# The first stage of an attention reordered: the first batch's keys and queries ahead, their rests on VectorE, other projections, modulation and stacks in the first two steps

## The chip, the cores and the metric

The kernel runs on 1 core of a Trainium2 chip. The metric is the device time of one execution in microseconds (us). The engines are TensorE (PE in the rows; PEld its weight loads), VectorE (DVE), ScalarE (ACT), GpSimd (POOL) and SyncE (SP), which issues nearly all DMAs. They run their own instruction lists in order and meet through semaphores.

## The reference

Two layers of a transformer with adaptive normalisation, on 4 sequences of 256 tokens with 512 features. Layer 0 is what the change touches. From a condition vector c (4 x 512) six modulations come: `silu(c) @ wmod`, as shift, scale and gate of the attention and of the feed-forward. Then

```
h = layernorm(x) * (1 + scale) + shift
q, k, v = h @ wq, h @ wk, h @ wv        # 32 query heads, 8 key/value heads of 16
x = x + gate * (softmax(q k^T / 4, causal) v) @ wo
```

Behind it come a mixture of 16 experts (2 chosen per token) with a shared expert, and layer 1: a linear attention with a memory matrix, and a dense feed-forward of 1376. The change leaves all of that alone.

## The kernel before

Tokens lie in 8 tiles of 128 (`t`); a batch `c` is two of them, `j` = 0, 1. Products of full precision are made of three matmuls on parts (`three`): each operand is split into a rounded `hi` part (a ScalarE copy to fp32r) and the rest, `lo` = whole - `hi`, made by GpSimd or VectorE (`rest_of_...`, or a `tensor_tensor` with `subtract`). So every operand has three steps: it lands or is computed, is split, and its rest is made; the projection needs both.

`modulation(at)` makes one of the six modulations on TensorE (four matmuls; the gates, at = 2 and 5, in another shape that accumulates), `take_row(at)` copies it out of PSUM on ScalarE, `turn_row(at)` turns it by features with a small matmul, and `mod_columns` (VectorE) stores it as columns; `make_gate` forms the gates instead, with four small VectorE operations on 4 partitions. `norm_stats`, `ln_root` (GpSimd) and `norm_batch` make the normalised x, `turn_batch` transposes it, and `modulate_batch` (VectorE) and `modulate_rest` (ScalarE) apply scale and shift to a half each.

`project_kv(c, j)` and `project_q(c, j, part)` make keys and values, and queries, of a tile; `take_projected_kv` and `take_projected_q` copy them out as `k_parts`, `q_parts` (hi) and `k_whole`, `q_whole`, and `rest_of_k` and `rest_of_q` (GpSimd) add the rests. There is one `q_whole` and one `k_whole`, so a tile's copies wait for the rest of the tile before. `stack_k` and `stack_q(c, iblk, m)` turn them by matmuls into operands with 64 rows (hi and lo parts stacked), which `take_k` and `take_q` copy out; a query block `iblk` is the tile j = iblk.

The attention is a loop of 48 units u, 12 to a batch (`n = u % 12`). Of unit u: `score` on TensorE, `scores_max` on VectorE, `exponentials` on ScalarE, in the next unit `turn_scores` (TensorE) and `take_probs` (VectorE; one slot on ScalarE at the end), and two units later `weigh`, with the values. In between the engines' lists hold the next batch's preparation at units fixed by tables (`PROJECT_KV`, `STACK_Q`, ...). For batch 0 all preparation stands ahead of the loop. The order of each engine's list is written out by hand, so an instruction that waits holds back all behind it.

In units 0 and 1 the lists hold besides: `modulation(4)` and `(5)`, `turn_row(4)`, the rests of the gate weights (`gw_parts`, line 1348) and `make_gate(0, 1)`, all needed later. GpSimd runs `sum_group(h)` (lines 685 and 687), which adds up layer 1's weights, two a batch, in the places that modulations left in `wmod`; each is loaded as soon as `mod_mm` says that modulation(4) or (5) is done (line 527), and stands ahead of GpSimd's `rest_of_batch` of the next batch (line 679).

## Time and profile before

| | |
|---|---|
| time, 3 runs | 828.03 us median (827.25 to 831.82) |
| profiled execution | 827.67 us, span 825.9 us |
| busy share of the span | TensorE 90%, VectorE 51%, ScalarE 47%, GpSimd 46% |
| granted TensorE clock, mean | 0.971 |
| attention loop | first score at 52.32 us |

Times in rows are us from the start of the span. In a timeline row the columns are the start, the length of the merged piece, the engine, line and operation, what is written and read, the count, and in brackets how long the engine had been idle and what ended that. Ends of matmuls are modelled, and two that follow each other overlap in the rows; so starts tell the rate. In the window rows PEclk is the granted clock of TensorE as a share of 2.4 GHz.

### The profile page before, as it was taken

The page shows a single profiled execution, that of the slowest core. Times are in us where ns is not written, and L with a number is a line of the kernel's source. Part 1 is how long each engine was busy: PE and PEld are TensorE (multiplying, and loading weights), DVE is VectorE, ACT ScalarE, POOL GpSimd, SP SyncE. Part 2 cuts the span into 40 slices and gives each one's busy share as a digit, 9 for nine tenths or more (in the row PEclk, how much of TensorE's full clock was granted, in tenths as well). Part 3 has the DMA queues.
Part 4 walks back from the last instruction along what each step waited for, and adds up shares of the span by engine and source line. Part 5 has one row for each costly group of instructions (what it writes and reads, how often), then busy time and mean ns, then how long its engine had stood idle before and what let it go on. Part 6 is the DMA issues. An engine that isn't in the chain of part 4 may idle for free.

```text
span 825.9 us, 12463 instructions
## 1 busy us (share of the span) xinstructions
PE 746.9 (90%) x4378; PEld 575.4 (70%) x4378; DVE 420.9 (51%) x796; ACT 391.4 (47%) x997; POOL 378.8 (46%) x293
## 2 busy tenths in 40 slices
PE   4687999999879999899999994899999999999996
PEld 2445777868657778776666632778888778887885
DVE  2517677676775847622111129796986642122013
ACT  2356797897891445123444433345445333242421
POOL 2424141513230465432222147867677567665652
PEclk9978999999999999899999997799999999999999
DMA  8334130020401334259956764542223212324221
GB/s 353 133 105 131 48 113 18 23 106 2 155 1 61 119 115 191 85 192 346 384 179 210 244 243 147 160 144 77 77 89 115 77 69 85 115 77 166 76 90 52
DMA packets 35244, 106.81 MB, mean 129 GB/s; under 512 B 5024, under 2 KB 6048, under 8 KB 31472
## 3 DMA queue, kind: packets, MB, share of 16 engines
q1 hardware_dynamic: 24656, 81.37, 27.7%
q0 software_dynamic: 3760, 12.32, 5.1%
q10 hardware_dynamic: 6768, 12.32, 4.0%
q8 instruction: 37, 0.61, 0.3%
q14 instruction: 23, 0.19, 0.1%
HBM read 89.45 MB, written 16.55 MB: 128 GB/s over the span
## 4 chain that ended last, share of the span: by engine, by line
PE 41%; DVE 6%; POOL 4%; issue 2%; ACT 1%; DMA 0%; POOLq 0%; DVEq 0%; ACTq 0%
PE ps L1706 10%; PE ps L1708 9%; PE ps L1707 9%; PE ps L2106 7%; PE ps L2120 3%; PE ps L2094 1%; POOL pair_row L807 1%; PE ps L2199 1%; DVE wmod L1640 1%; POOL w_lo L702 1%; DVE x L1645 1%; DVE xn L1370 1%; POOL act_lo L737 1%; DVE x L1377 1%; PE ps L1962 1%
## 5 line engine op out<-in xcount | busy, mean ns | idle before, releaser
L1706 PE MATMUL ps<-act_hi,w_hi 128*128 128x512 f32 x304 | 121.8, 401 | 7.5 <-POOL act_lo L737 3.6
L1708 PE MATMUL ps<-act_hi,w_lo 128*128 128x512 f32 x304 | 119.5, 393 | 0.0
L1707 PE MATMUL ps<-act_lo,w_hi 128*128 128x512 f32 x304 | 119.5, 393 | 0.0
L975 ACT ACTIVATE probs<-ps,less_max 128x128 f32<-128x128 f32 (+1 forms) x256 | 105.2, 451 | 19.9 <-DVE less_max L1307 19.3
L702 POOL TENSOR_TENSOR w_lo<-w_in,w_hi 128x1024 fp32r<-128x1024 f32 (+1 forms) x46 | 98.0, 2130 | 27.6 <-ACT w_hi L857 27.5
L743 POOL TENSOR_TENSOR inner_lo<-inner,inner_hi 128x512 fp32r<-128x512 f32 x46 | 61.0, 1325 | 102.8 <-ACT inner_hi L1075 102.7
L1307 DVE TENSOR_REDUCE less_max<-ps 128x2 f32<-128x512 f32 (+1 forms) x96 | 61.9, 686 | 61.4 <-PE ps L1828 61.4
L1075 ACT ACTIVATE inner_hi<-inner 128x512 fp32r<-128x512 f32 x46 | 28.9, 628 | 132.2 <-PE ps L1708 80.5
L1706 PE MATMUL ps<-w_hi,inner_hi 128*128 128x512 f32 x184 | 75.1, 408 | 5.1 <-POOL inner_lo L743 2.5
L1423 DVE SCALAR_TENSOR_TENSOR inner<-ps,scales,silu 128x512 f32<-128x512 f32 x22 | 16.5, 750 | 117.1 <-PE ps L1708 95.5
L1708 PE MATMUL ps<-w_hi,inner_lo 128*128 128x512 f32 x184 | 73.0, 397 | 0.0
L1706 PEld LDWEIGHTS ps<-act_hi,w_hi 128*128 128x128 f32 x304 | 57.9, 190 | 21.5 <-issue 7.7
L1707 PE MATMUL ps<-w_lo,inner_hi 128*128 128x512 f32 x184 | 72.9, 396 | 0.0
L2106 PE MATMUL ps<-w_expert,h_row 128*128 x248 | 61.2, 390 | 6.3 <-issue 3.0
L1708 PEld LDWEIGHTS ps<-act_hi,w_lo 128*128 128x128 f32 x304 | 57.8, 190 | 12.4
L1707 PEld LDWEIGHTS ps<-act_lo,w_hi 128*128 128x128 f32 x304 | 58.0, 191 | 11.5
L781 POOL DMA_INDIRECT h<-h_rows,slot_tok x31 | 30.3, 978 | 75.3 <-PE ps L2094 74.2
L708 POOL TENSOR_TENSOR w_lo<-w_in,w_hi 128x512 fp32r<-128x512 f32 x46 | 60.9, 1323 | 6.1 <-ACT w_hi L864 6.1
L975 ACT ACTIVATION_READ_ACCUMULATOR probs<-ps,less_max 128x1 f32 x256 | 60.7, 237 | 0.0
L2106 PEld LDWEIGHTS ps<-w_expert,h_row 128*128 128x128 f32 x248 | 45.0, 190 | 18.9 <-issue 14.1
L1317 DVE COPY probsT<-ps 128x512 f32<-128x512 f32 x88 | 56.7, 682 | 0.2 <-PE ps L1840 0.2
L1840 PE MATMUL ps<-ident,probs 128*128 128x128 f32 x384 | 51.9, 277 | 2.2 <-ACT probs L975 2.1
(222 smaller groups left out, 1470.5 us busy)
## 6 DMA issues: line engine op xcount, KB each, us to landing
w_expert<-in_experts SPq DMA_DIRECT2D x16, 768.0 KB, 7.4
w_in<-in_dense SPq DMA_DIRECT2D x22, 512.0 KB, 3.6
wmod<-in_wmod SPq DMA_DIRECT2D x8, 1024.0 KB, 9.2
wmod<-in_heads_wo SPq DMA_DIRECT2D x8, 1024.0 KB, 4.8
slot_rows<-xn ACTq DMA_DIRECT2D x31, 256.0 KB, 4.0
w_in<-in_dense SPq DMA_DIRECT2D x22, 256.0 KB, 2.6
w_in<-in_shared SPq DMA_DIRECT2D x8, 512.0 KB, 5.0
gates<-gates_d SPq DMA_DIRECT2D x4, 1024.0 KB, 4.9
```

The lines of the kernel that those rows point to most:

```text
L702: g.tensor_tensor(w_lo[:, r, 0:used], w_in[:, r, 0:used], w_hi[:, r, 0:used].bitcast(FP), ALU.subtract).then_inc(up_lo, 1)
L708: g.tensor_tensor(w_lo[:, r, W_UP:W_ALL], w_in[:, r, W_UP:W_ALL], w_hi[:, r, W_UP:W_ALL].bitcast(FP), ALU.subtract).then_inc(down_lo, 1)
L743: g.tensor_tensor(inner_lo[:, r], inner[:, r], inner_hi[:, r].bitcast(FP), ALU.subtract).then_inc(inner_lo_done, 1)
L781: g.indirect_dma_start(out=x_slot[r], out_offset=None, in_=d["h_rows"][:, :], in_offset=bass.IndirectOffsetOnAxis(ap=slot_tok[:, s:s + 1], ...
L975: ins = a_.activation(probs[:, slot, cols], ps[:, slot, cols], ACT.Exp, bias=less_max[:, slot, p:p + 1], accum_out=prob_sums[:, sum_of(u % ...
L1307: v.tensor_reduce(less_max[:, slot, 0:heads], ps[:, slot, :].rearrange("p (h s) -> p h s", h=heads), AX.X, ALU.max, negate=True).then_inc( ...
L1317: v.tensor_copy(probsT[:, slot, :], ps[:, slot, :]).then_inc(probs_taken[i], 1)
L1706: t_.matmul(out, w[0], xs[0], start=first, stop=False)
L1707: t_.matmul(out, w[0], xs[1], start=False, stop=False)
L1708: return t_.matmul(out, w[1], xs[0], start=False, stop=last)
L1840: ins = t_.transpose(ps[:, slot, at * P:(at + 1) * P], probs[:, slot, c:c + P], ident[:])
L2106: ins = t_.matmul(ps[:, 2 + s % 2, 0:2 * P], xT_slot[s % 2][:, k * P:(k + 1) * P], w_expert[:, at, k * 2 * P:(k + 1) * 2 * P], start=k == ...
```

## The change

The input transfers are cut differently: x comes as tiles 0 and 1, the other six later; the key and value part of `wqkv` comes ahead of the query part. On TensorE `turn_row(0)` stands ahead of `modulation(1)`; eight matmuls that write nothing used later run before the projections; K/V of both tiles are projected one after the other (the second into bank 7), then Q of the first tile only; before the loop only `modulation(2)` and the first of eight `stack_q` are left. Q of the second tile, modulations 3 to 5 and the other stacks go into units 0 and 1. The first batch's rests go from GpSimd to VectorE (`first_lo`), those of the query part of `wqkv` and of `wo` are separate, and `wo`'s is made in unit 0, ahead of `take_probs(0)`, since `wo_in` now shares its room with `probsT`. `norm_stats` and `ln_root` go by batch instead of by four tiles; those of batches 2 and 3 stand in units 1 and 2 on VectorE, and behind `sum_group(0)` and `(1)` on GpSimd. The core of the diff:

```diff
-MOD_BANK = (0, 1, 2, 3, 6, 7, 0, 1, 4, 5, 0, 1)
+MOD_BANK = (0, 1, 6, 7, 6, 7, 0, 1, 4, 5, 0, 1)
 UNITS = 3 * NKV // 2
...
+def kv_bank(c, j):
+    return 7 if (c, j) == (0, 1) else 5
...
         k_whole = sb("k_whole", [P, NKV, HD], FP, early)
         loading = ExitStack()
         wqkv_in = sb("wqkv_in", [P, KC, QKV], FP, loading)
...
         loading.close()
...
+        loading = ExitStack()
+        wo_in = sb("wo_in", [P, KC, D], FP, loading)
+        loading.close()
...
             for l in range(2):
                 sp.dma_start(cond[:, l], d["cond"][l]).then_inc(small_in, 16)
             sp.dma_start(wmod[:, 0], d["wmod"][0, 0]).then_inc(wmod_in[0], 16)
-            sp.dma_start(x[:, 0:TH], d["x"][:, 0:TH]).then_inc(x_in[0], 16)
+            sp.dma_start(x[:, 0:2], d["x"][:, 0:2]).then_inc(x_in[0], 16)
             sp.dma_start(wmod[:, 1], d["wmod"][0, 1]).then_inc(wmod_in[1], 16)
-            sp.dma_start(wqkv_in[:], d["wqkv"]).then_inc(wqkv_arrived, 16)
-            sp.dma_start(x[:, TH:NT], d["x"][:, TH:NT]).then_inc(x_in[1], 16)
+            sp.dma_start(wqkv_in[:, :, D:QKV], d["wqkv"][:, :, D:QKV]).then_inc(wkv_arrived, 16)
+            sp.dma_start(wqkv_in[:, :, 0:D], d["wqkv"][:, :, 0:D]).then_inc(wq_arrived, 16)
             def load_mod(at):
...
+            sp.dma_start(x[:, 2:NT], d["x"][:, 2:NT]).then_inc(x_in[1], 16)
...
-                    if c == 0:
-                        rest_of_q(c, j)
-                if c == 0:
-                    ln_root(1)
-                else:
+                if c >= 1:
+                    rest_of_batch(c)
+                    for j in range(2):
+                        rest_of_k(c, j)
                     for j in range(2):
                         rest_of_q(c, j)
                 for h in range(2 * c, 2 * c + 2):
                     sum_group(h)
+                    if c == 0:
+                        ln_root(2 + h)
             def root(v):
...
             take_row(0)
             take_row(1)
-            act.wait_ge(wqkv_arrived, 16)
-            a_.activation(wqkv_hi[:], wqkv_in[:], ACT.Copy).then_inc(wqkv_hi_done, 1)
+            act.wait_ge(wkv_arrived, 16)
+            a_.activation(wqkv_hi[:, :, D:QKV], wqkv_in[:, :, D:QKV], ACT.Copy).then_inc(wqkv_hi_done, 1)
             act.wait_ge(mod_cols, 2)
             modulate_rest(0)
             split_batch(0)
-            act.wait_ge(wo_arrived, 16)
-            a_.activation(wo_hi[:], wo_in[:], ACT.Copy).then_inc(wqkv_hi_done, 1)
+            act.wait_ge(wq_arrived, 16)
+            a_.activation(wqkv_hi[:, :, 0:D], wqkv_in[:, :, 0:D], ACT.Copy).then_inc(wqkv_hi_done, 1)
+            act.wait_ge(const_ready, 1)
             for j in range(2):
                 take_projected_kv(0, j)
-                take_projected_q(0, j)
-                take_row(2 + j)
-            act.wait_ge(const_ready, 1)
-            act.wait_ge(wqkv_lo_done, 2)
+            take_projected_q(0, 0)
             for part in range(2):
                 take_k(0, part)
-            for m in range(4):
-                take_q(0, 0, m)
-            for m in range(2):
-                take_q(0, 1, m)
-            act.wait_ge(late_in, 4 * 16)
-            a_.activation(gw_parts[:, :, 0:E], gw[:], ACT.Copy).then_inc(gw_split, 1)
+            take_row(2)
+            act.wait_ge(wqkv_lo_done, 2)
+            take_q(0, 0, 0)
             def exponentials(u, i):
...
                 if u >= 1 and by_scalar(u - 1):
                     take_probs(u - 1, 1)
+                if u == 0:
+                    take_projected_q(0, 1)
                 exponentials(u, 1)
                 if u == 0:
+                    take_q(0, 0, 1)
+                    take_row(3)
+                    take_q(0, 0, 2)
+                    take_q(0, 0, 3)
+                    act.wait_ge(wo_arrived, 16)
+                    a_.activation(wo_hi[:], wo_in[:], ACT.Copy).then_inc(wqkv_hi_done, 1)
+                if u == 1:
                     take_row(4)
+                    for m in range(2):
+                        take_q(0, 1, m)
                     take_row(5)
+                    for m in range(2, 4):
+                        take_q(0, 1, m)
+                    act.wait_ge(late_in, 4 * 16)
+                    a_.activation(gw_parts[:, :, 0:E], gw[:], ACT.Copy).then_inc(gw_split, 1)
             if by_scalar(B * UNITS - 1):
                 take_probs(B * UNITS - 1, 1)
...
                 ins.then_inc(h32_done, 1)
+            def first_lo(done, lo, whole, hi):
+                v.tensor_tensor(lo, whole, hi, ALU.subtract).then_inc(done, 1)
+            def rest_of_first_q(j):
+                dve.wait_ge(q_taken, j + 1)
+                first_lo(q_lo_done, q_parts[:, j, :, 1::2, :], q_whole[:].unsqueeze(2).to_broadcast([P, NH, 2, HD]),
+                         q_parts[:, j, :, 0::2, :].bitcast(FP))
+            def rest_of_first_k(j):
+                dve.wait_ge(kv_taken, j + 1)
+                first_lo(k_lo_done, k_parts[:, j, :, 2:4, :], k_whole[:].unsqueeze(2).to_broadcast([P, NKV, 2, HD]),
+                         k_parts[:, j, :, 0:2, :].bitcast(FP))
             norm_stats(0)
+            dve.wait_ge(ln_rstd, 1)
+            norm_batch(0)
             mod_columns(0, 0)
             mod_columns(0, 1)
             dve.wait_ge(mod_cols, 2)
-            dve.wait_ge(ln_rstd, 1)
-            norm_batch(0)
             modulate_batch(0)
             dve.wait_ge(wqkv_hi_done, 1)
-            v.tensor_tensor(wqkv_lo[:], wqkv_in[:], wqkv_hi[:].bitcast(FP), ALU.subtract).then_inc(wqkv_lo_done, 1)
+            first_lo(wqkv_lo_done, wqkv_lo[:, :, D:QKV], wqkv_in[:, :, D:QKV], wqkv_hi[:, :, D:QKV].bitcast(FP))
+            dve.wait_ge(act_hi_done, 1)
+            first_lo(act_lo_done, act_lo[:, :, 0:S], h32[:, 0], act_hi[:, :, 0:S].bitcast(FP))
+            dve.wait_ge(wqkv_hi_done, 2)
+            first_lo(wqkv_lo_done, wqkv_lo[:, :, 0:D], wqkv_in[:, :, 0:D], wqkv_hi[:, :, 0:D].bitcast(FP))
+            for j in range(2):
+                rest_of_first_k(j)
+            rest_of_first_q(0)
             norm_stats(1)
-            dve.wait_ge(wqkv_hi_done, 2)
-            v.tensor_tensor(wo_lo[:], wo_in[:], wo_hi[:].bitcast(FP), ALU.subtract).then_inc(wqkv_lo_done, 1)
             make_gate(0, 0)
-            dve.wait_ge(wqkv_lo_done, 2)
-            mod_columns(0, 3)
-            dve.wait_ge(ln_rstd, 2)
             def scores_max(u):
...
                 scores_max(u)
+                if u == 0:
+                    rest_of_first_q(1)
+                    mod_columns(0, 3)
+                    dve.wait_ge(ln_rstd, 2)
+                    norm_batch(1)
+                    dve.wait_ge(wqkv_hi_done, 3)
+                    first_lo(wqkv_lo_done, wo_lo[:], wo_in[:], wo_hi[:].bitcast(FP))
+                    dve.wait_ge(wqkv_lo_done, 3)
                 if u >= 1:
                     take_probs(u - 1)
...
+                if u in (1, 2):
+                    norm_stats(u + 1)
                 if b + 2 < B and n == TURN_XN + 4:
+                    dve.wait_ge(ln_rstd, b + 3)
                     norm_batch(b + 2)
...
                 tokens = slice(c * S + j * P, c * S + (j + 1) * P)
                 pe.wait_ge(act_lo_done, c + 1)
-                if j == 1:
+                if j == 0:
+                    pe.wait_ge(h32_rest, c + 1)
+                elif c >= 1:
                     pe.wait_ge(kv_taken, 2 * c + 1)
-                else:
-                    pe.wait_ge(h32_rest, c + 1)
                 for k in range(KC):
-                    ins = three(ps[:, 5, 0:QKV - D], (act_hi[:, k, tokens], act_lo[:, k, tokens]),
+                    ins = three(ps[:, kv_bank(c, j), 0:QKV - D], (act_hi[:, k, tokens], act_lo[:, k, tokens]),
                                 (wqkv_hi[:, k, D:QKV], wqkv_lo[:, k, D:QKV]), k == 0, k == KC - 1)
...
-            turn_batch(0)
             pe.wait_ge(const_bf, 1)
+            for _ in range(8):
+                t_.matmul(ps[:, 7, :].rearrange("p (h s) -> p h s", s=P), ident_bf[:],
+                          ident_bf[:].unsqueeze(1).to_broadcast([P, REP, P]), start=True, stop=True)
             pe.wait_ge(wqkv_lo_done, 1)
             for j in range(2):
                 project_kv(0, j)
-                project_q(0, j, 0)
-                project_q(0, j, 1)
-                modulation(2 + j)
-            stack_k(0, 0)
-            stack_k(0, 1)
-            turn_row(3)
-            for m in range(4):
-                stack_q(0, 0, m)
-            for m in range(2):
-                stack_q(0, 1, m)
-            pe.wait_ge(row_ev, 4)
-            pe.wait_ge(mod_cols, 3)
+            pe.wait_ge(wqkv_lo_done, 2)
+            for part in range(2):
+                project_q(0, 0, part)
+            for part in range(2):
+                stack_k(0, part)
+            modulation(2)
+            stack_q(0, 0, 0)
             for u in range(B * UNITS):
                 b, n = u // UNITS, u % UNITS
...
                 if u == 0:
+                    for part in range(2):
+                        project_q(0, 1, part)
+                    stack_q(0, 0, 1)
+                    pe.wait_ge(k_ev, 2)
+                    modulation(3)
+                    stack_q(0, 0, 2)
+                    turn_row(3)
+                    stack_q(0, 0, 3)
+                if u == 1:
+                    pe.wait_ge(row_ev, 3)
                     modulation(4)
+                    for m in range(2):
+                        stack_q(0, 1, m)
+                    pe.wait_ge(mod_cols, 3)
                     modulation(5)
-                if u == 1:
+                    for m in range(2, 4):
+                        stack_q(0, 1, m)
                     turn_row(4)
                 if u == 2:
```

## Rows read from the trace of the kernel before

**Rows 1.** Windows: busy us (and instructions) of each engine, then granted clock, DMA share, GB/s

```profile
50.00:55.00 5.00, 4.55 (x22) 3.05 (x26) 0.99 (x2) 3.19 (x6) 0.00 (x0) 0.50 0.00 0
...
82.00:212.00 130.00, 126.59 (x1272) 99.59 (x1271) 92.63 (x172) 108.05 (x410) 45.10 (x26) 1.00 0.15 52
```

**Rows 2.** Timeline of TensorE's matmuls, from the start to unit 4

```profile
7.08 1.94 PE L1721 MATMUL ps<-wmod,silu_c 128*32 128x512 f32 x8 [7.08 <-DMA wmod<-in_wmod]
...
13.91 3.58 PE L1737 MATMUL ps<-tile_sum,mod_row 128*128 128x4 f32 x16
18.79 1.97 PE L1748 MATMUL ps<-ident,xn 128*128 128x128 f32 x8 [1.30 <-DVE xn L1273]
27.54 0.55 PE L1706 MATMUL ps<-wqkv_hi,act_hi 128*128 128x256 f32 x1 [6.78 <-POOL act_lo L679]
...
33.63 3.62 PE L1718 MATMUL ps<-wmod,silu_c 128*32 128x512 f32 x8
37.18 0.39 PE L1706 MATMUL ps<-wqkv_hi,act_hi 128*128 128x256 f32 x1
...
41.60 1.06 PE L1721 MATMUL ps<-wmod,silu_c 128*32 128x512 f32 x8
...
52.32 1.11 PE L1825 MATMUL ps<-k_stack,q_stack 64*128 64x128 f32 x8
...
56.04 4.89 PE L1718 MATMUL ps<-wmod,silu_c 128*32 128x512 f32 x8
...
80.82 0.39 PE L1706 MATMUL ps<-wqkv_hi,act_hi 128*128 128x256 f32 x1
```

**Rows 3.** Timeline of VectorE

```profile
9.54 2.47 DVE L1262 BATCH_NORM_STATS2 stats<-x 128x6 f32<-128x512 f32 x4 [4.35 <-DMA x<-in_x]
...
20.80 1.00 DVE L1282 TENSOR_SCALAR h<-ps,modc 128x256 f32<-128x256 f32 x2 [2.06 <-PE ps L1748]
21.71 3.35 DVE L1294 TENSOR_TENSOR wqkv_lo<-wqkv_in,wqkv_hi 128x3072 fp32r<-128x3072 f32 x1
...
37.90 0.42 DVE L1250 TENSOR_SCALAR h<-mod_row 4x512 f32<-4x512 f32 x1 [7.72 <-ACT mod_row L885]
...
39.52 0.68 DVE L1254 SCALAR_TENSOR_TENSOR gate_row<-h,gate_row 4x512 f32<-4x512 f32 x1
...
66.11 2.73 DVE L1252 SCALAR_TENSOR_TENSOR gate_row<-h,mod_row 4x512 f32<-4x512 f32 x1
...
71.00 1.29 DVE L1307 TENSOR_REDUCE less_max<-ps 128x4 f32<-128x512 f32 x2
...
75.28 1.29 DVE L1307 TENSOR_REDUCE less_max<-ps 128x4 f32<-128x512 f32 x2 [0.89 <-PE ps L1828]
```

**Rows 4.** Timeline of ScalarE; 54.74 is the first of unit 0's eight exponentials, 57.49 what follows them

```profile
21.96 1.06 ACT L890 ACTIVATE act_hi<-h 128x1024 fp32r<-128x1024 f32 x1
25.71 1.91 ACT L948 ACTIVATE wo_hi<-wo_in 128x2048 fp32r<-128x2048 f32 x1 [2.69 <-DMA wo_in<-in_wo]
...
47.84 1.09 ACT L930 ACTIVATE q_stack<-ps 128x512 fp32r<-128x512 f32 x2 [0.82 <-PE ps L1793]
...
54.74 0.37 ACT L975 ACTIVATE probs<-ps,less_max 128x128 f32<-128x128 f32 x1 [0.27 <-DVE less_max L1307]
...
57.49 0.63 ACT L885 ACTIVATE mod_row<-ps 128x512 f32<-128x512 f32 x1
```

**Rows 5.** Timeline of GpSimd

```profile
12.80 1.04 POOL L675 TENSOR_TENSOR rstd<-var_eps,minus_half 128x4 f32<-128x4 f32 x1
23.09 4.19 POOL L679 TENSOR_TENSOR act_lo<-h,act_hi 128x1024 fp32r<-128x1024 f32 x1 [9.25 <-ACT act_hi L890]
...
65.73 2.57 POOL L685 TENSOR_TENSOR wmod<-wmod 128x1024 f32<-128x1024 f32 x1 [0.70 <-DMA wmod<-in_heads_wo]
...
75.64 2.35 POOL L679 TENSOR_TENSOR act_lo<-h,act_hi 128x1024 fp32r<-128x1024 f32 x1 [5.67 <-ACT act_hi L890]
```

**Rows 6.** DMA issues: line, engine, count, KB each, median us from issue to landing

```profile
wmod<-in_heads_wo SPq DMA_DIRECT2D x8, 1024.0 KB, 4.8
```

More of the change, by code:

```diff
@@ L1015, in _ @@
                         at = STACK_Q[iblk][m]
-                        if at == 0 and n == 1:
+                        if at == 0 and n == 1 and b >= 1:
                             take_q(b, iblk, m)
@@ L1255, in make_gate, with norm_stats @@
                 dve.wait_ge(gate_row_done, 2 * l + w + 1)
-            def norm_stats(n):
-                tiles = half_tiles(n % 2)
-                dve.wait_ge(x_in[n % 2], 16)
-                for j, t in enumerate(tiles):
-                    v.bn_stats(stats[:, j, :], x[:, t, :]).then_inc(ln_tmp, 1)
-                dve.wait_ge(ln_tmp, TH * (n + 1))
-                for j, t in enumerate(tiles):
-                    ins = v.bn_aggr(mv0[:, t, :], stats[:, j, :])
+            def norm_stats(c):
+                dve.wait_ge(x_in[min(c, 1)], 16)
+                at = 2 * (c % 2)
+                for j in range(2):
+                    v.bn_stats(stats[:, at + j, :], x[:, 2 * c + j, :]).then_inc(ln_tmp, 1)
+                dve.wait_ge(ln_tmp, 2 * (c + 1))
+                for j in range(2):
+                    ins = v.bn_aggr(mv0[:, 2 * c + j, :], stats[:, at + j, :])
                 ins.then_inc(ln_stats, 1)
-                dve.wait_ge(ln_stats, n + 1)
+                dve.wait_ge(ln_stats, c + 1)
             def norm_batch(c):
@@ L1799, in stack_k @@
                     pe.wait_ge(kv_taken, 2 * c + 2)
-                else:
+                elif c >= 1:
                     pe.wait_ge(k_ev, 2 * c + 1)
@@ L1806, in stack_k @@
                         at = a * S + j * P
-                        ins = t_.matmul(ps[:, 5, at:at + P], both, ident_r[:], start=True, stop=True)
+                        ins = t_.matmul(ps[:, kv_bank(c, part), at:at + P], both, ident_r[:], start=True, stop=True)
                 ins.then_inc(k_turned, 1)
@@ L1884, in _ @@
             modulation(0)
+            turn_row(0)
             modulation(1)
-            turn_row(0)
+            turn_batch(0)
             turn_row(1)
-            turn_batch(0)
             pe.wait_ge(const_bf, 1)
+            for _ in range(8):
+                t_.matmul(ps[:, 7, :].rearrange("p (h s) -> p h s", s=P), ident_bf[:],
+                          ident_bf[:].unsqueeze(1).to_broadcast([P, REP, P]), start=True, stop=True)
             pe.wait_ge(wqkv_lo_done, 1)
@@ L1939, in _ @@
                     for m in range(4):
-                        if n == 0 == STACK_Q[iblk][m]:
+                        if n == 0 == STACK_Q[iblk][m] and b >= 1:
                             stack_q(b, iblk, m)
```

33 lines of the change are left out of this document (16 added, 17 removed).

## The prediction

> **What bounds the kernel now.** I read four views in this order. The table of windows shows TensorE at work nearly all the time from 82 us to 212 us, with a granted clock of 1.00 [rows 1]: there the attention is bound by TensorE, so whatever makes it start earlier moves the end by as much, and the later loads are all released by semaphores of this program, so they move along. Before 82 us TensorE is not the bound: the timeline shows it waiting 6.78 us for the rests that GpSimd and VectorE make (first projection at 27.54), and the first score at 52.32 [rows 2]. VectorE's timeline gives the serial list between unit 0 and unit 2 [rows 3], ScalarE's the evictions, splits and exponentials [rows 4], GpSimd's the rest of the first batch [rows 5]. "Unit" is one step u of the loop. My anchor is VectorE's maxima of unit 2, at 71.00 before [rows 3]: behind them both kernels do nearly the same.
>
> **From the start to the first score.** The first modulation is still released by its weights at 7.08, ends 9.02, and its eviction takes 0.60 (as any 128x512 copy on ScalarE). x, 1 MB, landed 2.46 later at 9.54 [rows 2, 3]. Cut to 0.5 MB it lands at 8.3, and wmod 1 (1 MB) at 10.8, before TensorE is ready for it, since turn_row(0) now stands ahead: 9.83 to 11.6 (half of the 3.58 of two). Modulation 1 ends 13.55, turn_batch(0) (1.97) at 15.5, turn_row(1) at 17.25; its eviction at 14.2 is in time [rows 2]. xn is made by 12.3: x at 8.3, 1.23 for two statistics (half of the 2.47 of four), root 1.35 (1.04 and a small one ahead [rows 5]), 1.0 for two norms (like the modulation, 1024 elements), so it is hidden. Modulating h: 17.5 to 18.5, against 20.80 to 21.80 [rows 3]. Gain so far 3.3 us.
> Rests, all now on VectorE: 3072 elements took 3.35 us, 1.09 per 1024 with 0.08 fixed [rows 3]. K/V weights 18.4 to 19.55; ScalarE splits h 18.6 to 19.66 (1.06) and Wq until 21.5 (1.91 for 2048) [rows 4]; act_lo 19.7 to 20.87; Wq's rest 21.55 to 23.8. In the old order act_lo took GpSimd 4.19 and ended 27.28 [rows 5]. GpSimd ran against wqkv_lo: alone the same instruction takes 2.35 [rows 5], and 25.06 (end of wqkv_lo) plus 2.2 is 27.28.
> By the Trainium skill ("SBUF — State Buffer", Who interferes with whom) VectorE with two SBUF inputs and a GpSimd instruction that reads SBUF exclude one another, the later waiting out the other. The trace agrees, with 4.19 against 2.35.
> TensorE: K/V of both tiles from 21.1, 1.5 us each at full rate, to 24.1. (37.18 to 41.60 is K/V and Q of a tile, 4.42 for twelve matmuls of 256 columns and twelve of 512: 1.5 and 2.9 [rows 2].) They go into two banks with no wait between them. I take the full rate because the new eight matmuls fill the 3.6 us before; half rate adds up to 1.2. Q of tile 0 takes 2.9: 24.1 to 27.0. ScalarE turns it over in 1.5 (1.02 for 1024 elements like the split, 0.49 more for 512) [rows 4], to 28.5; the K tiles are taken and their rests made (0.35 to 0.7 each on VectorE, by the slope) inside Wq's and Q's time; Q's rest on VectorE 1.17. stack_k twice to 27.95; their copies end 29.55. Now modulation(2), the gate, stands in TensorE's list ahead of stack_q: 3.62 us [rows 2], 27.9 to 31.5. It costs about 1.7 us beyond the 29.7 at which q's rest is ready. stack_q, its copy and the handovers 1.4 (0.82 that ScalarE waits for a stack, and 0.60 [rows 4]): first score at 32.85, against 52.32: 19.5 us earlier. Wq (14.5 landed), the rest of x (23) and Wo (25.7, the sum of bytes being the same as before [rows 4]) are all in time. Smaller pieces of wqkv could slow its transfer; bounds 0 and 1 us, hidden in both.
>
> **From the first score to unit 2.** Here it gives much back, as work moved in has to be done one after the other:
> - maxima of unit 0 wait for make_gate (2.3 us behind the row taken at 32.15, from its first 0.42 to its last 0.68 [rows 3]): 34.5. Four exponentials 1.4 (half of 54.74 to 57.49 [rows 4]), to 36.6.
> - Q of tile 1 on TensorE 33.9 to 36.9, its two copies to 38.4, four exponentials to 39.8, take_q to 40.35, take_row(3) to 40.85, turn_row(3), stack_q(0,0,3), its take: 43.1 at full rate. turn_row costs between 1.0 and 1.95; TensorE is idle before it, so I add 0.45, the middle.
> - Wo's split on ScalarE 1.91, its rest on VectorE 2.25: 47.3. VectorE does this ahead of the maxima of unit 1, though the score of unit 1 is there at 43.7, so this is a new stall of 3.6 us. It ends at 47.3; two maxima 1.29; the eight exponentials of unit 1 (2.75) end 50.75.
> - take_row(4), two take_q, take_row(5), two take_q, gw: 6 copies at 0.49 apart and 0.25: 54.0. TensorE has modulation(5) done at 50.4 (from 46.8, behind score 1, turn_scores, modulation(4) 1.06 [rows 2] and two stacks); needed at 52.25. Its weights are asked for at 38 and take 5 [rows 6].
> - VectorE waits for gw: 54.05, the four small ones some 0.35, make_gate 2.3. Before, the last three of its four operations took 4.9 (66.11 to 71.00) instead of the 1.9 of 38.3 to 40.2; the one of 0.68 took 2.73 beside GpSimd's sum of 65.73 to 68.30 [rows 3, 5]. sum_group(0) now runs 50.7 to 54.4 (asked for at 45.7, 5 us to land [rows 6], 2.35 and 1.3) and sum_group(1) cannot start before VectorE's norm_stats(2), which stands behind the gate. norm_stats(2) adds 1.5: maxima of unit 2 at 58.3.
> 71.00 - 58.3 = 12.7 us. Off that, norm_stats(3) in unit 2 puts 1.45 in VectorE's list where it had 0.89 idle [rows 3], and the score of unit 4 comes 0.35 later; and the 0.45 from above. Gain 12.7 - 0.35 - 0.45 = 11.9.
> GpSimd's act_lo for batch 1: norm_stats(3) ends 4.95 behind the anchor, root 1.35, rest 2.35 [rows 5]: 8.7 behind it, needed by project_kv 9.8 behind it (80.82 - 71.00) plus 0.35 [rows 2, 3, 5]. Hidden by 1.4 us.
> **Sum.** Span 825.9 - 11.9 = 814.0; the profiled execution took 827.67, 1.77 outside its span, so 815.8; the median of the runs, 828.03, stands 0.36 above it: 816.1.
>
> **Rivals.**
> (a) The clock falls in the stretch from 37 to 44, where TensorE has only small pieces between waits. For it: before, after the stacks with waits, the granted clock was 0.50 (1.2 GHz) in 50 to 55 [rows 1], and modulation(5) took 4.89 instead of 3.62 [rows 2]. Against it: Q projection and modulation(3) lie within. Then turn_scores, modulation(4), stacks and modulation(5) end at about 54.5 instead of 50.4, take_row(5) starts 2.3 later, and the rest follows: 818.5.
> The Trainium skill ("TensorE: Matmul & The Clock Gate", Part 1) has the array run at half clock after idleness and at full clock after sustained work; by it this rival holds if those pieces count as idle.
> (b) GpSimd becomes the wait: the chain sum_group(0), root, sum_group(1), root, act_lo has 1.4 us of slack. A collision like the one above (4.19 for 2.35) costs 1.84, or sum_group(0) slips into make_gate (up to 2). Against it: in its way VectorE mostly reads PSUM. 817.5 to 819.
> (c) The gain is absorbed before TensorE's stretch, by some wait that I have at nothing: 826 to 828. For it: of the 19.5 us at the first score only 12.7 are left at unit 2, so more could go the same way. Against it: TensorE's full windows.
> (d) Slower: with the loop of batch 0 entered differently, the clock stays at half in 82 to 107 us of before, where TensorE is the bound. 25 us of full-rate work would take up to 25 more: 829 to 841. It decides from 12 us of such work on. Against: 1.00 over the whole of 82 to 212 us before [rows 1].
> **Numbers.** Forecast 0.62 (own range 813.5 to 818), (a) 0.18, (b) 0.10, (c) 0.04, (d) 0.02, a start earlier than I have (early turn_row at full rate, 0.9 each) 0.04: 813. Range 812.5 to 820.5. About 0.5% (4 us) is what a measurement of this kernel can tell from no change. Faster 0.94, within 0.03 (most of c), slower 0.03 (d and part of c).
>
> **What would show it.** First K/V matmul near 21.1, first score near 32.9, maxima of unit 0 near 34.5 and of unit 1 near 47.3 behind Wo's rest, six copies and gw behind unit 1's exponentials, maxima of unit 2 near 58.3, project_kv of batch 1 near 69, all later windows as before but 12 us sooner. Wrong if modulation(5) takes over 4 us, if make_gate(0,1) is over 3 us, if project_kv is released by act_lo, or if the distance from unit 4 to the end is not that of before.

## The result, and the profile after

The changed kernel takes 816.77 us (median of 4 executions, 816.37 to 822.24), the kernel before 829.64 (4, 827.25 to 831.82): a ratio of 0.9862, 95% interval 0.9818 to 0.9907. A second measurement gave 819.84 (4, 816.04 to 821.59) against 829.07 (7) and 0.9905 (0.9877 to 0.9933). So it is faster in both, by 12.9 us in the first and 9.2 in the second, though by less than 2%; the forecast was 816.1, which the second measurement misses by 3.7. The profiled execution took 816.95, with a span of 815.4 against 825.9.

TensorE's timeline of the changed kernel; the rows answer to [rows 2]. L1763 and L1766 are modulations, L1782 is turn_row, L1937 the eight unused matmuls (the filler), L1751 begins a projection, L1870 a unit's score, L1885 is turn_scores:

```profile
9.75 1.86 PE L1782 MATMUL ps<-tile_sum,mod_row 128*128 128x4 f32 x8 [0.71 <-ACT mod_row L895]
...
16.74 3.57 PE L1937 MATMUL ps<-ident_bf 128*128 128x512 bf16 x8
20.66 0.36 PE L1751 MATMUL ps<-wqkv_hi,act_hi 128*128 128x256 f32 x1 [0.35 <-issue]
...
23.57 0.42 PE L1751 MATMUL ps<-wqkv_hi,act_hi 128*128 128x512 f32 x1
...
27.32 3.62 PE L1763 MATMUL ps<-wmod,silu_c 128*32 128x512 f32 x8
...
32.37 0.66 PE L1870 MATMUL ps<-k_stack,q_stack 64*128 64x128 f32 x8 [0.84 <-ACT q_stack L941]
...
40.33 1.52 PE L1782 MATMUL ps<-tile_sum,mod_row 128*128 128x4 f32 x8 [1.65 <-ACT mod_row L895]
...
44.60 1.92 PE L1885 MATMUL ps<-ident,probs 128*128 128x128 f32 x8
46.45 1.59 PE L1766 MATMUL ps<-wmod,silu_c 128*32 128x512 f32 x8
...
49.01 3.62 PE L1763 MATMUL ps<-wmod,silu_c 128*32 128x512 f32 x8
...
63.12 1.12 PE L1870 MATMUL ps<-k_stack,q_stack 64*128 64x128 f32 x8 [5.00 <-DVE probsT L1352]
...
70.28 0.39 PE L1751 MATMUL ps<-wqkv_hi,act_hi 128*128 128x256 f32 x1
```

The first projection comes at 20.66 instead of 27.54, the first score at 32.37 instead of 52.32. Of these 20 us half is gone by the second batch's K/V, 70.28 against 80.82. From there to the end of the span it is 745.1 us in both kernels: nothing more is won or lost in the profiled executions.

VectorE's timeline, against [rows 3]:

```profile
19.34 1.23 DVE L1307 TENSOR_TENSOR act_lo<-h,act_hi 128x1024 fp32r<-128x1024 f32 x1
21.14 2.29 DVE L1307 TENSOR_TENSOR wqkv_lo<-wqkv_in,wqkv_hi 128x2048 fp32r<-128x2048 f32 x1 [0.58 <-ACT wqkv_hi L959]
...
45.26 2.29 DVE L1307 TENSOR_TENSOR wo_lo<-wo_in,wo_hi 128x2048 fp32r<-128x2048 f32 x1 [2.30 <-ACT wo_hi L1055]
47.59 1.29 DVE L1342 TENSOR_REDUCE less_max<-ps 128x4 f32<-128x512 f32 x2
48.80 1.28 DVE L1352 COPY probsT<-ps 128x512 f32<-128x512 f32 x2
54.52 0.94 DVE L1390 TENSOR_TENSOR gw_parts<-gw,gw_parts 128x64 fp32r<-128x64 f32 x1 [4.44 <-ACT gw_parts L1064]
...
55.61 1.42 DVE L1271 TENSOR_SCALAR h<-mod_row 4x512 f32<-4x512 f32 x1
...
60.54 1.29 DVE L1342 TENSOR_REDUCE less_max<-ps 128x4 f32<-128x512 f32 x2
```

Here are unit 1's maxima behind Wo's rest, then 4.44 us of waiting for ScalarE's last copy (gw), then the gate, and unit 2's maxima at 60.54. The gw rest takes 0.94 (0.23 in the run "sums behind") and the gate's first operation 1.42 (0.42 in [rows 3]). ScalarE's timeline has the copy of modulation(5)'s row, which follows the stacks' copies without idle time, and gw's copy:

```profile
52.67 0.59 ACT L895 ACTIVATE mod_row<-ps 32x512 f32<-32x512 f32 x1
...
54.23 0.26 ACT L1064 ACTIVATE gw_parts<-gw 128x64 fp32r<-128x64 f32 x1
```

GpSimd's timeline tells why those two took so long, and what it had left ahead of project_kv (its act_lo ends 68.80, needed at 70.28):

```profile
53.02 2.36 POOL L694 TENSOR_TENSOR wmod<-wmod 128x1024 f32<-128x1024 f32 x1 [20.89 <-DMA wmod<-in_heads_wo]
55.45 1.30 POOL L696 TENSOR_TENSOR wmod<-wmod 128x512 f32<-128x512 f32 x1
...
66.43 2.37 POOL L688 TENSOR_TENSOR act_lo<-h,act_hi 128x1024 fp32r<-128x1024 f32 x1
```

The windows of the changed kernel show the clock down between the first score and unit 4, and 1.00 behind it, as before [rows 1]:

```profile
32.40:60.50 28.10, 23.77 (x142) 15.63 (x142) 15.67 (x26) 16.58 (x49) 3.65 (x2) 0.88 0.43 152
60.50:70.30 9.80, 7.08 (x49) 4.54 (x49) 8.84 (x18) 7.99 (x37) 7.71 (x7) 0.65 0.56 182
70.30:200.00 129.70, 126.25 (x1270) 99.50 (x1266) 93.50 (x173) 107.80 (x408) 43.81 (x25) 1.00 0.15 50
```

### The profile page after: what moved, and what is told of

Read it like the earlier page. It is cut to its first block, busy times and chain, and to the rows that moved or that the text cites. A ratio compares the mean times of both kernels' runs of the same rounds, so it can differ in the third digit from the quotient of the medians.

```text
span 815.4 us, 12488 instructions
## 1 busy us (share of the span) xinstructions
PE 746.4 (92%) x4386; PEld 574.8 (70%) x4386; DVE 423.8 (52%) x802; ACT 391.3 (48%) x998; POOL 368.8 (45%) x292
## 4 chain that ended last, share of the span: by engine, by line
PE 41%; DVE 7%; POOL 4%; issue 2%; ACT 1%; DMA 0%; POOLq 0%; DVEq 0%; ACTq 0%
PE ps L1751 9%; PE ps L1753 9%; PE ps L1752 9%; PE ps L2165 7%; PE ps L2179 3%; PE ps L2153 1%; POOL pair_row L817 1%; PE ps L2258 1%; DVE wmod L1685 1%; POOL w_lo L711 1%; DVE x L1690 1%; DVE xn L1415 1%; POOL act_lo L747 1%; DVE x L1422 1%; PE ps L2021 1%
## 5 line engine op out<-in xcount | busy, mean ns | idle before, releaser
L1751 PE MATMUL ps<-act_hi,w_hi 128*128 128x512 f32 x304 | 121.4, 399 | 7.7 <-POOL act_lo L747 3.8
L1751 PE MATMUL ps<-w_hi,inner_hi 128*128 128x512 f32 x184 | 74.8, 406 | 5.2 <-POOL inner_lo L753 2.5
L1751 PEld LDWEIGHTS ps<-act_hi,w_hi 128*128 128x128 f32 x304 | 57.9, 190 | 21.8 <-issue 7.9
L1885 PE MATMUL ps<-ident,probs 128*128 128x128 f32 x384 | 52.8, 280 | 2.2 <-ACT probs L981 2.1
```

What stands on the lines that cost most here:

```text
L1751: t_.matmul(out, w[0], xs[0], start=first, stop=False)
L1885: ins = t_.transpose(ps[:, slot, at * P:(at + 1) * P], probs[:, slot, c:c + P], ident[:])
```

## The experiments

Seven runs are one profiled execution each of a variant of the changed kernel, two more tried versions that might beat it, and three timed these two and the changed kernel. With the same front the first K/V matmul comes anywhere from 19.51 to 20.73 (last section), so stages are compared from the first score where that matters, and the front itself from VectorE's modulation of h, which starts at 17.13 in the changed kernel.

| run | first K/V | first score | maxima unit 1 | maxima unit 2 | K/V batch 1 | router | first expert | span |
|---|---|---|---|---|---|---|---|---|
| before | 27.54 | 52.32 | 62.91 | 71.00 | 80.82 | 311.7 | 366.2 | 825.9 |
| changed | 20.66 | 32.37 | 47.59 | 60.54 | 70.28 | 301.2 | 355.8 | 815.4 |
| no filler | 21.11 | 35.38 | 50.45 | 63.57 | 73.33 | 304.3 | 358.9 | 818.4 |
| rests on GpSimd | 21.83 | 33.51 | 49.10 | 61.48 | 71.22 | 302.1 | 358.3 | 821.6 |
| weights whole | 22.42 | 36.68 | 51.80 | 64.74 | 74.55 | 305.5 | 359.8 | 818.9 |
| all ahead | 20.68 | 42.45 | 52.13 | 59.14 | 69.12 | 300.1 | 354.6 | 813.7 |
| sums behind | 19.80 | 31.51 | 47.10 | 58.06 | 68.02 | 298.9 | 353.4 | 812.5 |
| Wo early | 20.61 | 32.33 | 44.74 | 60.49 | 70.23 | 301.2 | 357.4 | 820.5 |
| gate late | 19.51 | 31.22 | 45.54 | 54.27 | 65.73 | 296.6 | 352.5 | 812.0 |
| four edits | 20.67 | 32.38 | 44.04 | 54.83 | 66.21 | 297.7 | 352.1 | 811.3 |
| all ahead, edits | 20.73 | 43.42 | 49.35 | 53.43 | 64.40 | 296.1 | 351.7 | 813.8 |

(Starts in us, from the timelines; "router" is VectorE's first MAX8 of the logits.)

**No filler.** The eight unused matmuls are left out.

```diff
-            for _ in range(8):
-                t_.matmul(ps[:, 7, :]..., ident_bf[:], ident_bf[:]..., start=True, stop=True)
```

> The changed kernel without the eight unused matmuls ahead of the first projection; all else the same. Theory A (they hold TensorE's rate at full for the K/V projections): without them the 24 K/V matmuls go at 0.213 us apart instead of 0.118, so the first Q matmul comes at about 25.8 us instead of 23.57, the first score at 34.6 instead of 32.37, and the span is about 2 us longer (817.5 against 815.4). Rival B (the turns and the modulation before them have the array at full rate anyway): K/V matmuls 0.118 apart, first score within 0.3 us of 32.4, span 815.4.

The first score comes at 35.38, the span is 3.0 us longer. From the first K/V matmul to the first Q matmul it takes 5.26 us (21.11 to 26.37), 0.219 for each of 24, against 2.91 with the filler: the half rate, 1.2 GHz. Theory A, and its price was undersized: 3.0 instead of 2, or 2.7 without the 0.27 by which this execution modulated h late (17.40).

**Rests on GpSimd.** act_lo and the rests of k and q of batch 0 go back.

```diff
             ln_root(0)
+            rest_of_batch(0)
+            for j in range(2):
+                rest_of_k(0, j)
+            rest_of_q(0, 0)
             ln_root(1)
+            rest_of_q(0, 1)
...
-            first_lo(act_lo_done, act_lo[:, :, 0:S], h32[:, 0], act_hi[:, :, 0:S].bitcast(FP))
```

> The changed kernel with act_lo, k and q rests of the first batch back on GpSimd; those of the weights stay on VectorE. Theory A (the gain at the front is from the order and the cut loads; the rests on VectorE save only about 1 us on the path, as GpSimd no longer runs beside a 3.35 us subtraction): act_lo starts at 19.35 and takes 2.35, Wq's rest on VectorE waits for it and ends about 24.0 instead of 23.43, q's rest (2.36) hides behind modulation(2). First score at 33 to 33.5 instead of 32.37, span at most 1 us longer. Rival B (the move to VectorE is what brings the gain): act_lo takes about 4.2 as before, first K/V matmul at about 23.7, first score 35 or later, span 818 or more.

Theory A. GpSimd's timeline of this run shows act_lo undisturbed, and q's rest behind modulation(2):

```profile
19.37 2.35 POOL L688 TENSOR_TENSOR act_lo<-h,act_hi 128x1024 fp32r<-128x1024 f32 x1 [8.44 <-ACT act_hi L905]
...
29.32 2.37 POOL L700 TENSOR_TENSOR q_parts<-q_whole,q_parts 128x1024 fp32r<-128x1024 f32 x1 [2.57 <-ACT q_whole L926]
```

h is modulated at 17.13 as in the changed kernel; the first score is 1.14 later, batch 1's K/V 0.94 later. So the move to VectorE is worth 1 us. (The span is 6.2 longer, of which 5.3 arise behind 302 us; see the last section.)

**Weights whole.** wqkv is split, and its rest made, in one piece ahead of act_lo.

```diff
-            first_lo(wqkv_lo_done, wqkv_lo[:, :, D:QKV], wqkv_in[:, :, D:QKV], wqkv_hi[:, :, D:QKV].bitcast(FP))
+            v.tensor_tensor(wqkv_lo[:], wqkv_in[:], wqkv_hi[:].bitcast(FP), ALU.subtract).then_inc(wqkv_lo_done, 2)
```

> The changed kernel with wqkv split on ScalarE and its rest made on VectorE in one piece each, ahead of act_lo, as before; the loads stay in two pieces. Theory A (cutting the weights is what lets act_lo and so the first projection come early): wqkv's rest ends at about 21.4, act_lo at 22.6, first K/V matmul at 22.8 instead of 20.66, Q follows without a wait at 25.7 instead of 23.57, first score at 34.5 and project_kv of batch 1 at 72.4 instead of 32.37 and 70.28. Rival B (it ends on Q's rest either way, 23.4 in one order, 22.6 in the other, and modulation(2) takes it up): first score less than 1 us later.

VectorE's timeline of this run:

```profile
17.83 3.36 DVE L1326 TENSOR_TENSOR wqkv_lo<-wqkv_in,wqkv_hi 128x3072 fp32r<-128x3072 f32 x1 [0.83 <-ACT wqkv_hi L955]
21.10 1.22 DVE L1306 TENSOR_TENSOR act_lo<-h,act_hi 128x1024 fp32r<-128x1024 f32 x1
```

First K/V at 22.42 and the first score 4.3 us later, where theory A had 22.8 and 2.1. But this execution modulated h at 16.00, 1.13 earlier than the changed kernel's. The run "gate late" below has the changed kernel's front and started like this one (h at 15.98, the filler at 15.59 against 15.61), so it is the fair partner: its first K/V came at 19.51, 2.9 us sooner, and its first score at 31.22, 5.5 us sooner. Of these 5.5, 2.9 are the order and 2.4 are the clock again: TensorE was idle 4.92 us between the filler and the first K/V matmul, and the 24 of them took 5.26 us instead of 2.82. So theory A, with both its size and the clock missed; the cut is the largest piece found. The clock's part is the same rate that the filler holds, so the two prices do not add up, and whether a longer filler would save it without the cut was not tested.

**All ahead.** The front stays; Q of the second tile, modulations 2 and 3 and six of eight stacks stand ahead of the loop, modulations 4 and 5 in unit 0, as before. Wo's split and rest and gw's split go ahead of the loop with them. On TensorE:

```diff
+            for j in range(2):
+                project_q(0, j, 0)
+                project_q(0, j, 1)
+                modulation(2 + j)
             for part in range(2):
                 stack_k(0, part)
-            modulation(2)
-            stack_q(0, 0, 0)
+            turn_row(3)
+            for m in range(4):
+                stack_q(0, 0, m)
+            for m in range(2):
+                stack_q(0, 1, m)
```

> The changed kernel with the front as it is up to Q of the first tile, but Q of the second tile, modulations 2 and 3, all of k and six of the eight stacks ahead of the loop again, as in the kernel before. Theory A (the front gives 7 us, spreading the rest over units 0 and 1 another 3): first score at about 45, unit 2's maxima at about 63.5, span 818.5. Rival B (the front alone gives all, since the moved work is done serially in either place): maxima of unit 2 at 60 to 61, span 815 to 816. Rival C (most is from the spreading): span 822 or more.

The first score is 10.1 us later, unit 2's maxima 1.40 earlier and batch 1's K/V 1.16 earlier than in the changed kernel; the span is 1.7 shorter. Rival B, and a little beyond: the front gives all of the gain, and spreading the rest over units 0 and 1 gives nothing on the path. Theory A had credited it with 3. The 1.4 us by which the changed kernel is even later are not the spread work itself. VectorE's timeline of this run, to be held against 54.52 and 55.61 above:

```profile
54.53 0.54 DVE L1381 TENSOR_TENSOR gw_parts<-gw,gw_parts 128x64 fp32r<-128x64 f32 x1
...
55.23 0.40 DVE L1263 TENSOR_SCALAR h<-mod_row 4x512 f32<-4x512 f32 x1
```

Both kernels reach gw's rest at the same 54.5 us. Here GpSimd's weight sum had begun at 51.28 instead of 53.02, since modulation(4) stands in unit 0, so it was out of the way of the gate: 0.40 and 1.02 us less in the two operations, all of the 1.4. The chains that reach 54.5 differ, though: in the changed kernel it is ScalarE's copies, here TensorE's modulations 4 and 5 ahead of unit 1's score (51.11). In "all ahead" the first score is 9.9 us ahead of before, and batch 1's K/V 11.7.

**Sums behind.** GpSimd's sum_group(0) and (1) follow the rest of batch 1, between the rests of k; the two roots that stood behind them go ahead.

```diff
-                for h in range(2 * c, 2 * c + 2):
-                    sum_group(h)
-                    if c == 0:
-                        ln_root(2 + h)
+                if c == 0:
+                    ln_root(2)
+                    ln_root(3)
+                    continue
...
+                    if c == 1:
+                        sum_group(j)
                     rest_of_k(c, j)
```

> The changed kernel with GpSimd's sum_group(0) and (1) moved behind rest_of_batch(1), between the rests of k, and root(2), root(3) ahead. Theory A (the 2.2 us by which unit 2's maxima came later than forecast are the collision of sum_group(0) with VectorE's gw rest, 0.94 instead of 0.22, and the gate's first operation, 1.42 instead of 0.41, plus half a us of other things): unit 2's maxima at 58.8 instead of 60.54, project_kv of batch 1 at 68.6 instead of 70.28, span 813.7. Rival B (TensorE or ScalarE is as late there): maxima earlier, but project_kv and the span move by less than 0.5 us.

VectorE's timeline of this run, the same two operations as above:

```profile
53.77 0.23 DVE L1394 TENSOR_TENSOR gw_parts<-gw,gw_parts 128x64 fp32r<-128x64 f32 x1 [4.19 <-ACT gw_parts L1068]
...
54.15 0.40 DVE L1275 TENSOR_SCALAR h<-mod_row 4x512 f32<-4x512 f32 x1
```

0.94 became 0.23 and 1.42 became 0.40. This run began 0.86 us early; from its first score unit 2's maxima come 26.55 later against 28.17, so 1.6 us are won (1.7 expected), and 1.4 are left at project_kv. Theory A.

**Wo early.** Wo's split goes behind take_k, its rest right behind unit 0's maxima.

```diff
                 scores_max(u)
                 if u == 0:
+                    dve.wait_ge(wqkv_hi_done, 3)
+                    first_lo(wqkv_lo_done, wo_lo[:], wo_in[:], wo_hi[:].bitcast(FP))
+                    dve.wait_ge(wqkv_lo_done, 3)
                     rest_of_first_q(1)
```

> The changed kernel with Wo's split on ScalarE in the gap behind take_k and its rest on VectorE right behind unit 0's maxima, so that nothing of Wo stands ahead of unit 1's maxima. Theory A (the stall of 3.6 us that the prediction counted is real for unit 1 but hidden behind modulation(5), its row and ScalarE's list): unit 1's maxima at about 44.7 instead of 47.59, unit 2's at 60 to 60.5, span at most 0.5 us less. Rival B (the stall is paid in full): unit 2's maxima at 57.5, span 812.5.

Unit 1's maxima come 2.85 us earlier, unit 2's 0.05. Theory A: behind unit 1 the copies wait for modulation(5) all the same. (The span is 5.1 longer, again all of it behind 301 us.)

**Gate late.** gw's rest, the bias and make_gate(0,1) go from unit 1 to unit 6.

```diff
-                if u == 1:
+                if u == 1:
+                    mod_columns(0, 4)
+                if u == 6:
                     dve.wait_ge(gw_split, 1)
...
-                    mod_columns(0, 4)
                     make_gate(0, 1)
```

> The changed kernel with VectorE's gw rest, bias operations and make_gate(0,1) moved from unit 1 to unit 6 (the gate's sign lies in a free row instead), mod_columns(0,4) left in unit 1. Theory A (VectorE's list between the maxima of units 1 and 2 sets the end): unit 2's maxima follow the score of unit 2 and norm_stats(2), at about 56.5 instead of 60.54; project_kv of batch 1 at 66.3 instead of 70.28; span about 811.7, or up to 1 us more where the moved 3 us of VectorE delay unit 7. Rival B (the loop gives it back behind unit 4): project_kv is 4 us earlier but the span falls by less than 1 us.

From the first score unit 2's maxima come 5.1 us earlier, batch 1's K/V 3.4, the router 3.5; the first expert only 2.1 and the end 2.2. So A holds up to the router, less 1.7 us by unit 4. The 1.3 us that go between the router and the first expert are a difference of the clock there (0.91 against 0.94, last section), not something that the loop gives back.

**Four edits.** The three above together (the gate's sign in a free row), and modulation(5) with its row in unit 2.

```diff
+                if u == 4:
+                    pe.wait_ge(row_ev, 6)
...
+                if u == 2:
+                    modulation(5)
```

> The changed kernel with four edits together: sums of GpSimd behind the next batch's rest, gate late, Wo early, and modulation(5) with its row moved from unit 1 to unit 2, where TensorE waited 5 us. Theory A (unit 1 is then bound by neither VectorE nor the gate): unit 2's maxima at about 52, project_kv of batch 1 at about 62, span 807 to 808. Rival B (ScalarE's list and the handovers of the stacks bound it all the same): unit 2's maxima at 55 or later, span 810 or more.

Neither quite: unit 2's maxima at 54.83, project_kv at 66.21, span 811.3, near to the numbers of B. TensorE's timeline of this run shows what stands in the way, though no run takes the two apart. In unit 1 turn_scores and modulation(4) run at half rate, and in unit 2 modulation(5) is now itself what the next score waits for:

```profile
44.23 1.92 PE L1891 MATMUL ps<-ident,probs 128*128 128x128 f32 x8
46.07 1.94 PE L1772 MATMUL ps<-wmod,silu_c 128*32 128x512 f32 x8
...
56.34 3.60 PE L1769 MATMUL ps<-wmod,silu_c 128*32 128x512 f32 x8
59.86 0.66 PE L1876 MATMUL ps<-k_stack,q_stack 64*128 64x128 f32 x8
```

**All ahead, with the edits.** The two last ideas together.

> The kernel with second Q, modulations 2 and 3 and most stacks ahead of the loop, and the same four edits. Theory A (where the preparation stands makes no difference, as its work is serial in either place): unit 2's maxima within 1.5 us of those of the run with the four edits on the changed kernel, span within 1.5 us. Rival B (with VectorE's waits gone, spreading lets the first units' work hide the stacks): 3 us or more later.

Unit 2's maxima at 53.43, 1.4 us before the four edits on the changed kernel, batch 1's K/V 1.8 before. Theory A within its bound for the maxima, on the side of "all ahead"; but the span, 813.8, is 2.5 longer than with the four edits, outside the bound: this execution lost 1.3 us to them between the router and the first expert (clock 0.91 against 0.94) and 2.9 behind it.

**Timed.** The changed kernel and both versions on one chip, with 7 executions of the kernel before:

> The changed kernel itself once more, to be compared on the same chip with the two below. All theories: ratio to the kernel before 0.985 to 0.988; single executions fall either near 816 or some 5 us above, since the sum of pair rows in layer 1 (VectorE, 128x1024) is held for 6.67 us in some executions and 2.2 us in others.

> The changed kernel with the four edits (sums behind, gate late, Wo early, modulation(5) in unit 2), timed. project_kv came 4.1 us earlier in one look. If nothing gives it back: ratio to the kernel before 0.981 (812.5). Rival: the expert loads, which bound the stage behind the router, and the pair rows take a part of it: 0.983 to 0.986.

> Nearly all preparation ahead of the loop, with the four edits, timed. project_kv came 5.9 us earlier than in the changed kernel in one look, while that run's span fell by only 1.6. If nothing gives it back: ratio to the kernel before 0.979 (811). Rival (the pair rows fall badly more often when the attention ends this early): 0.983 or above.

| | median, us | executions | ratio to before (95%) |
|---|---|---|---|
| changed | 819.84 | 816.04, 821.34, 818.34, 821.59 | 0.9905 (0.9877 to 0.9933) |
| four edits | 813.40 | 814.06, 812.74, 816.69, 811.87 | 0.9825 (0.9791 to 0.9859) |
| all ahead, edits | 815.15 | 814.85, 813.89, 815.66, 815.44 | 0.9840 (0.9817 to 0.9862) |

The changed kernel's ratio lies above what was expected, with two of four executions near 821.5; the one at 818.34 lies between the two values that were expected. Both versions beat both kernels. The interval of the four edits holds theory A's 0.981 and the rival's 0.983 alike, so neither is excluded. Between the two versions the intervals overlap. For "all ahead" the rival's number holds: it reached batch 1's K/V at 63.06 in its profiled execution, 7.1 us before the changed kernel in the same measurement (70.15), and ended only 1.2 us earlier (span 813.2 against 814.4). 1.5 us went between router and first expert and 3.7 behind it, where its pair rows took 6.67; whether that happens more often in this version four executions cannot tell.

## Why the prediction was right, and where not

**The front: right.** First K/V matmul forecast 21.1, came 20.66; act_lo 19.7 to 20.87, came 19.34 to 20.57; Wq's rest until 23.8, came 23.43; modulation(2) in the way of stack_q, 27.9 to 31.5, came 27.32 to 30.94; first score 32.85, came 32.37. The full rate of K/V was taken from the filler filling 3.6 us, which it does (16.74 to 20.31). The price without it, given as up to 1.2, was mis-sized: that is what the kernel before shows for the twelve K/V matmuls of one tile at half rate (2.69, from 27.54 to 30.23, instead of 1.5), and there are two tiles; the 24 took 2.35 longer, and the run shows 2.7 to 3.0. What was not seen is the split of this gain: the text named the old 4.19 us of act_lo on GpSimd, but GpSimd alone would do it at 1 us more, as it no longer meets a 3.35 us subtraction; the cut of the weights carries 2.9 by the order and up to 2.4 by the clock. The 3.3 us forecast up to the modulation of h came as 3.7 (17.13 against 20.80); how much of them is the cut of x and how much the early turn_row(0), no run separates.

**Units 0 and 1: the chain right, one cover wrong.** Unit 0's maxima 34.5, came 33.99; score of unit 1 there at 43.7, came 44.7 (it starts at 42.73, runs at half rate, and in "Wo early" the maxima start on it at 44.74); unit 1's maxima 47.3, came 47.59. So the new stall of 3.6 us was 2.85. But the step that put Wo's split and rest on the path to unit 2 does not hold. I took modulation(5) to be done at 50.4 with 1.85 us to spare. It was done at 52.63, as ScalarE reached its row (52.67): two chains tied, so taking Wo away gave 0.05 us. TensorE was late there because its clock was at half: turn_scores took 1.92 and modulation(4) 1.59, against 1.04 (in unit 2, at 56.52) and 1.06 [rows 2] at full rate. That is the mechanism of rival (a), which had a chance of 0.18: the granted clock is 0.50 from 42 to 46 us, so it fell within the stretch that the rival names, but it is back at 1.00 from 48 on, and modulation(5) itself ran in 3.62. What was held against it, the Q projection and modulation(3) within the stretch, did not keep the rate up.

**Unit 2: the term that was mis-sized.** Forecast 58.3, came 60.54, so 10.46 us of gain instead of 12.7. I had sum_group(0) from 50.7 to 54.4, ending just as VectorE needs the port. Its weights are released by modulation(4), which ended 48.0 instead of 45.7, so it ran 53.02 to 56.75 and cost 0.71 on gw's rest and 1.02 on the gate; the other 0.5 is gw's rest starting at 54.52 instead of 54.05. So, as far as the rows tell, the half rate of TensorE in unit 1 reached the path by way of the weight sum. The collision is the second half of rival (b). The sums-behind run gives back 1.6, and in "all ahead", where the sum began 1.7 us earlier, 1.4 of it is not paid.
The Trainium skill ("SBUF — State Buffer", Who interferes with whom) has VectorE and GpSimd exclude one another on the ports that they share, the second waiting for the whole of the first. The gate's first operation, 55.61 to 57.03, and GpSimd's, 55.45 to 56.75, agree: 0.28 after the one ended, the other did.

**Behind unit 2: right, but for one small charge.** The 0.35 us charged for norm_stats(3) was not paid: project_kv is 9.74 behind the anchor, 9.82 before. act_lo had 1.48 us to spare (1.4 forecast). From project_kv to the end both take 745.1.

**The sum.** 12.7 - 0.35 - 0.45 = 11.9 forecast, 10.5 measured in the span: 2.2 too much at unit 2, 0.8 of deductions which were either not due or already in it. So the span was forecast 1.4 us short, 814.0 against 815.4. That the time is off by less, 816.1 against 816.77, is luck: the profiled execution spent 1.55 us outside its span instead of 1.77, and the median lies 0.18 below it instead of 0.36 above. The second measurement, 819.84, is 3.7 above the forecast and inside its range. Slower (d) did not happen: the clock is 1.00 from 70.30 to 200.00. Absorbed (c) did not either; what some executions lose, they lose behind the router, by things that the prediction does not name: see below.

## What to carry to other kernels

Ahead of a loop bound by TensorE, list for each engine what stands before the first projection, and cut an operand where its first part alone can release the matmuls (5.5 us here between two executions that started alike, 2.4 of them by the clock). An earlier first score is not yet a gain: with the preparation moved into the first steps of the loop it came 10 us earlier, and yet VectorE stood before the same small operation at the same 54.5 us. Follow the chain to the step in which the loop becomes bound, and count the gain there. Put small operations that nobody waits for (a gate, a bias, weight sums) behind that point, and expect that removing one of two chains that end together gives nothing.

## What the runs showed of the hardware

**A filler holds the rate, and the rate's rise is not at a fixed time.** Without the filler (TensorE idle for 3.96 us), or with 4.92 us between it and the K/V matmuls ("weights whole"), 24 matmuls of 256 columns took 5.26 us instead of 2.91; with 2.03 us between, in "gate late" (2.82) and "Wo early", they kept the full rate. In the run "gate late", whose front is that of the changed kernel, the rise came earlier, inside turn_batch; the first K/V was at 19.51, 1.15 us sooner. TensorE's timeline of that run, to be held against 1.71 and 3.57 in the changed kernel:

```profile
14.78 0.95 PE L1783 MATMUL ps<-tile_sum,mod_row 128*128 128x4 f32 x8
15.59 1.89 PE L1938 MATMUL ps<-ident_bf 128*128 128x512 bf16 x8
19.51 0.36 PE L1752 MATMUL ps<-wqkv_hi,act_hi 128*128 128x256 f32 x1 [2.03 <-issue]
```

From 5 to 15 us the granted clock is 1.00 in the window rows while the matmuls run at half rate (the eight of the first modulation take 1.93 instead of 1.06), so there the starts of the matmuls tell, not that column.

**One VectorE operation can wait out four of GpSimd's.** Among executions of one kernel some are 5 us longer (822.24 against 816.37 to 816.95). Two differences between profiled executions go that way. The first: in the run "Wo early", the sum of pair rows (128x1024, 1.23 us when alone) took 6.67. VectorE's timeline of that run:

```profile
513.92 6.67 DVE L1622 TENSOR_TENSOR pair_row<-pair_row 128x1024 f32<-128x1024 f32 x1
```

and GpSimd's:

```profile
514.53 1.28 POOL L711 TENSOR_TENSOR w_lo<-w_in,w_hi 128x512 fp32r<-128x512 f32 x1
515.76 1.27 POOL L753 TENSOR_TENSOR inner_lo<-inner,inner_hi 128x512 fp32r<-128x512 f32 x1
516.99 1.28 POOL L717 TENSOR_TENSOR w_lo<-w_in,w_hi 128x512 fp32r<-128x512 f32 x1
518.23 1.27 POOL L711 TENSOR_TENSOR w_lo<-w_in,w_hi 128x512 fp32r<-128x512 f32 x1
```

The four stand back to back, and VectorE's ends 1.1 us after the last. It was not the second to come: its row starts 0.61 us before the first of them, while GpSimd was busy with an indirect DMA (513.57 to 514.52). In the changed kernel's profiled execution the two alternated instead, each near 2.2 us:

```profile
514.14 2.19 DVE L1622 TENSOR_TENSOR pair_row<-pair_row 128x1024 f32<-128x1024 f32 x1
...
515.21 2.25 POOL L753 TENSOR_TENSOR inner_lo<-inner,inner_hi 128x512 fp32r<-128x512 f32 x1
```

6.67 was seen in three of fourteen profiled executions ("Wo early", "rests on GpSimd", and "all ahead, edits" in the second measurement), about 2.2 in four, and 1.2, undisturbed, in seven. From the first expert matmul to the end those three took 463.1, 463.3 and 462.7 us, the changed kernel and before 459.6 and 459.7. The other execution of "all ahead, edits" took 462.1 too, with 2.20 in that row. Why the order falls one way or the other was not settled: in the three, VectorE's row starts 0.33 to 0.35 us into that indirect DMA, but the changed kernel in the second measurement had 0.29 there and took 1.21.

**The clock splits executions between the router and the first expert.** From one to the other it took 54.3 to 54.6 us in seven of the profiled executions in the table and 55.6 to 56.2 in the other four, in no order that an edit explains. The granted clock of that stretch is 0.94 in each of the seven and 0.91 in each of the four, and the three of the second measurement agree (54.4 us at 0.94, and twice 55.9 at 0.91). The window rows of the changed kernel and then of "gate late":

```profile
301.23:355.80 54.57, 51.37 (x240) 43.05 (x240) 28.91 (x67) 16.55 (x24) 27.67 (x19) 0.94 0.42 144
```

```profile
296.59:352.50 55.91, 52.93 (x239) 44.42 (x239) 27.86 (x67) 16.55 (x24) 27.80 (x19) 0.91 0.41 140
```

TensorE is busy for 52.93 us instead of 51.37 with the same matmuls, and the DMA engines for only 0.42 and 0.41 of their time, so it is not the loading of weights that bounds this stretch (they are at 1.01 later, from 370 to 400 us, in the changed kernel). What makes the clock come back later in some executions was not tested.

The two differences, 1.1 to 1.6 us here and 3.1 to 3.7 with the pair rows, are of the size by which the changed kernel's executions differ, and by which it measured 816.8 once and 819.8 the other time. But no slow execution of the changed kernel has a trace, so that these are their cause is not shown.
